# Routed experts with stationary copied weights, routing rows by Pool in the attention, first weight copies ahead of the last shared update, and another order of Pool's work in the last FFN

### What does this kernel compute?

```python
def _L2_ffn_ref(x, w1s, w2s, w3s, W1, W2, W3, Wg):      # 8 experts, 128 -> 512 -> 128
    def geglu(x, w1, w2, w3):
        return jax.nn.gelu(x @ w1, approximate=False) * (x @ w2) @ w3
    xf = x.reshape(-1, C)                                # 2048 tokens
    shared = geglu(xf, w1s, w2s, w3s)
    idx = jnp.argmax(xf @ Wg, axis=-1)
    final = jnp.zeros_like(xf)
    for e in range(N_EXPERTS):
        y = geglu(xf, W1[e], W2[e], W3[e])
        final = final + jnp.where((idx == e)[:, None], y, 0.0)
    return (shared + final).reshape(B, T, C)

def bitlinear(x, w, b):                                  # the fourth layer's FFN: bitlinear, gelu, bitlinear
    xq = act_quant(rmsnorm(x))                           # scale 127 / max|row|, rounded
    return jnp.einsum('bsd,fd->bsf', xq, weight_quant(w)) + b
...
x = x + _L2_xattn_ref(_layernorm(x), ctx_1024, ctx_1024, ...)
x = x + _L2_ffn_ref(_layernorm(x), ...)
x = x + _L3_xattn_ref(_layernorm(x), ctx_1024, ctx_1024, ...)
x = x + _L3_ffn_ref(_layernorm(x), ...)
```

### What was edited?

In the routed experts the token tile becomes the moving operand and 128x128 blocks of the weights the stationary one, so that the hidden layer comes out turned already: `pe_gT` and `copyT` go. The expert's W1 and W2 are first copied to fixed buffers, W1 by ScalarE and W2 by VectorE, each of which loads the expert's register. The 16 rows for the routing are written by Pool, chunk by chunk, in the attention; the columns of the first two chunks are made in the attention's last step; Pool's scatter waits for `pos` and no longer for `etab`; the first shared update comes later in VectorE's list. In the last FFN Pool's powers come earlier in its list, and the fourth chunk's rows later in those of VectorE, TensorE and ScalarE.

```diff
-DVE1 = once(..., "prefix_read", "route")
+DVE1 = once(..., "prefix_read", "pos", "route")
-        gT = ymask[:].rearrange("p u b d -> p u (b d)")
+        w1_now = ymask[:].rearrange("p u b d -> p u (b d)")
+        w2_now = ctx_in[:].rearrange("p u b d -> p u (b d)")
...
                 elif l == 1:
                     pool_rstd_chunk(pool, n, c)
+                    moe_rows_pool(pool, c)
...
+        def routed_first_weights(dve):
+            dve.wait_ge(s_dve1, DVE1["route"])
+            dve.wait_ge(s_w5e, 16 * len(loads5e))
+            for n in range(2):
+                dve_weights(dve, n, expert(dve, n))
...
-            for c in range(NC):
-                rstd_ready(dve, norm(st), c)
-                for b in range(c * CB, (c + 1) * CB):
-                    ins = dve.tensor_scalar(rowx[:, b, 0:P], x_sb[:, b, :], mv[:, b, 0:1], rstd[:, b:b + 1],
-                                            ALU.subtract, ALU.mult)
-                ins.then_inc(s_xn, 1)
...
             mul(4)
-            update(0)
...
-            dve.tensor_copy(pos[:], rs[:, 5, :])
+            dve.tensor_copy(pos[:], rs[:, 5, :]).then_inc(s_dve1, 1)
...
             dve.tensor_scalar(etab[:], tj, float(NE - 1), None, ALU.min).then_inc(s_dve1, 1)
+            update(0)
             for g in range(6, NC * FK):
                 mul(g)
-                if g % FK == 0:
+                if g > FK and g % FK == 0:
                     update(g // FK - 1)
+            routed_first_weights(dve)
             update(NC - 1)
+
+        def moe_columns_pe(pe, c):        # as columns(c) before
...
+        def moe_first_columns_pe(pe):     # the tail of attention_pe(pe, 1, ...), in its last step
+            for c in range(2):
+                moe_columns_pe(pe, c)
...
             def up(g):
...
+                if g < 2:
+                    pe.wait_ge(s_xup, past(upd(ST_ATT[1], B - 2 + g)))
...
-            columns(0)
-            columns(1)
             logits(0)
             up(0)
...
-        def pe_up(pe, n, e):
+        def pe_up(pe, n):
...
-            pe.matmul(bank[u][:], xs[:, u, :], wslice(e, 0, FF), start=True, stop=True)
-            pe.matmul(bank[2 + u][:], xs[:, u, :], wslice(e, FF, FF), start=True, stop=True).then_inc(s_h, 1)
-
-        def pe_gT(pe, n):
-            u = n % 2
-            pe.wait_ge(s_g, past(n))
-            pe.wait_ge(s_gt, past(n - 2))
-            for f in range(FK):
-                mm = pe.transpose(bank[4 + u][:, f * P:(f + 1) * P], gl[:, u, f * P:(f + 1) * P], ident)
-            mm.then_inc(s_gtp, 1)
+            for ps, w, ready, done in ((bank[u], w1_now, s_w1n, s_h), (bank[2 + u], w2_now, s_w2n, s_h2)):
+                pe.wait_ge(ready, past(n))
+                for f in range(FK):
+                    mm = pe.matmul(ps[:, f * P:(f + 1) * P], w[:, u, f * P:(f + 1) * P], xs[:, u, :], start=True, stop=True)
+                mm.then_inc(done, 1)
 
         def pe_down(pe, n, e):
-            pe.wait_ge(s_gt, past(n))
+            pe.wait_ge(s_g, past(n))
             pe.wait_ge(s_yo, past(n - 1))
             for f in range(FK):
-                mm = pe.matmul(bank[7][:, 0:P], gT[:, n % 2, f * P:(f + 1) * P], wslice(e, 2 * FF + f * P, P),
+                mm = pe.matmul(bank[7][:, 0:P], gl[:, n % 2, f * P:(f + 1) * P], wslice(e, 2 * FF + f * P, P),
                                start=(f == 0), stop=(f == FK - 1))
...
         def moe_pe(pe):
             pe.wait_ge(s_dve1, DVE1["route"])
             pe.wait_ge(s_w5e, 16 * len(loads5e))
+            e = {n: expert(pe, n) for n in range(2)}
             pe.wait_ge(s_sm, past(NC * FK - 1))
-            e = {n: expert(pe, n) for n in range(2)}
             pe_tileT(pe, 0)
             pe_tileT(pe, 1)
             moe_shared_down_pe(pe, NC - 1)
-            pe_up(pe, 0, e[0])
+            pe_up(pe, 0)
             pe.wait_ge(s_su, past(NC - 1))
-            for j in range(NX + 1):
+            for j in range(NX):
                 if j + 1 < NX:
-                    pe_up(pe, j + 1, e[j + 1])
+                    pe_up(pe, j + 1)
                 if j + 2 < NX:
                     pe_tileT(pe, j + 2)
-                if j > 0:
-                    pe_down(pe, j - 1, e.pop(j - 1))
+                pe_down(pe, j, e.pop(j))
                 if j + 2 < NX:
                     e[j + 2] = expert(pe, j + 2)
-                if j < NX:
-                    pe_gT(pe, j)
...
         def moe_act(act):
...
                 gelu(g)
+            act.wait_ge(s_dve1, DVE1["route"])
+            act.wait_ge(s_w5e, 16 * len(loads5e))
+            e = {n: expert(act, n) for n in range(2)}
+            for n in range(2):
+                act_weights(act, n, e.pop(n))
             act_tile(act, 0)
             act_tile(act, 1)
+            e[2] = expert(act, 2)
             act_gelu(act, 0)
             for j in range(NX - 1):
+                if j + 2 < NX:
+                    act_weights(act, j + 2, e.pop(j + 2))
                 act_gelu(act, j + 1)
                 if j + 2 < NX:
                     act_tile(act, j + 2)
+                if j + 3 < NX:
+                    e[j + 3] = expert(act, j + 3)
+
+        def act_weights(act, n, e):
+            act.wait_ge(s_h, past(n - 2))
+            act.activation(w1_now[:, n % 2, :], wslice(e, 0, FF), ACT.Copy).then_inc(s_w1n, 1)
+
+        def dve_weights(dve, n, e):
+            dve.wait_ge(s_h2, past(n - 2))
+            dve.tensor_copy(w2_now[:, n % 2, :], wslice(e, FF, FF)).then_inc(s_w2n, 1)
 
         def moe_dve(dve):
...
+            e = {2: expert(dve, 2)}
             mul(0)
-            mul(1)
-            copyT(0)
             for j in range(NX):
                 if j + 2 < NX:
-                    mul(j + 2)
+                    dve_weights(dve, j + 2, e.pop(j + 2))
+                if j + 1 < NX:
+                    mul(j + 1)
+                if j + 3 < NX:
+                    e[j + 3] = expert(dve, j + 3)
                 down(j)
-                if j + 1 < NX:
-                    copyT(j + 1)
...
+        def moe_rows_pool(pool, c):
+            pool.wait_ge(s_st, past(2 * (2 * (B + CB - 1) + 1) + 1))
+            for b in range(c * CB, (c + 1) * CB):
+                ins = pool.tensor_scalar(rowx[:, b, 0:P], x_sb[:, b, :], mv[:, b, 0:1], rstd[:, b:b + 1],
+                                         ALU.subtract, ALU.mult)
+            ins.then_inc(s_xn, 1)
+
         def moe_pool(pool):
-            pool.wait_ge(s_dve1, DVE1["route"])
+            pool.wait_ge(s_dve1, DVE1["pos"])
...
                         scales(quants.index(n))
                     if 0 <= n < B:
                         quant(n)
-                    if i == CB:
+                    if i == CB + 2:
                         rows_peak(3)
-                    if i == CB + 1:
+                    if i == CB + 3:
                         rows_scale(3)
...
-                if 1 < i // CB + 1 < NC and i % CB == 1:       # in bit_pe and in bit_act
+                if 1 < i // CB + 1 < NC and i % CB == 2:
...
             bit_pool_quant(pool, 2)
+            power(0)
             bit_pool_rows(pool, 3)
             bit_pool_residual(pool, 2)
-            power(0)
+            power(1)
             bit_pool_quant(pool, 3)
             bit_pool_residual(pool, 3)
-            for g in range(1, len(BIT_GROUPS)):
+            for g in range(2, len(BIT_GROUPS)):
                 power(g)
```

More of the change, by code:

```diff
@@ L148 @@
 DVE1 = once("sums", "ternary0", "bit_tern", "amax_col", "amax_row", "corr_terms", "corr_negmax", "corr_G", "corr_w",
-            "rolled_sb", "corr_out", "gmean", "t_bias", "onehot", "prefix_read", "route")
+            "rolled_sb", "corr_out", "gmean", "t_bias", "onehot", "prefix_read", "pos", "route")
 ACT1 = once("bit_copies", "kF", "corr_exp", "g1", "g2", "g3")
@@ L364, in build_program @@
         s_rl = [item("s_rl_even", 16), item("s_rl_odd", 16)]
-        s_xtp, s_xs, s_h, s_gl, s_g, s_gtp, s_gt, s_o, s_yo = (
-            item(f"s_moe_{k}") for k in ("xtp", "xs", "h", "gl", "g", "gtp", "gt", "o", "yo"))
+        s_w1n, s_w2n = item("s_moe_w1_copied"), item("s_moe_w2_copied")
+        s_xtp, s_xs, s_h, s_h2, s_gl, s_g, s_o, s_yo = (
+            item(f"s_moe_{k}") for k in ("xtp", "xs", "h", "h2", "gl", "g", "o", "yo"))
         s_bh, s_bb, s_bg, s_bsq, s_bms, s_bpw, s_bq, s_btp, s_bt, s_bo, s_bx = (
@@ L1693, in moe_route_dve @@
             dve.tensor_scalar(etab[:], tj, float(NE - 1), None, ALU.min).then_inc(s_dve1, 1)
+            update(0)
             for g in range(6, NC * FK):
                 mul(g)
-                if g % FK == 0:
+                if g > FK and g % FK == 0:
                     update(g // FK - 1)
+            routed_first_weights(dve)
             update(NC - 1)
+        def moe_columns_pe(pe, c):
+            t = tjob(ST_MOE, c)
+            pe.wait_ge(s_xn, past(t - NC))
+            pe.wait_ge(s_xT, past(t - 2))
+            for k in range(CB):
```

(39 more changed lines are left out.)

### Where does the old version spend its time?

How to read it: one execution, slowest core, us unless ns; L and a number is a source line. 1 busy time by engine, 2 the same in 40 slices (tenths; PEclk the granted TensorE clock), 3 DMA queues, 4 the chain that set the end, 5 groups by cost and what they waited for, 6 DMA issues and landing times.

```text
span 670.2 us, 14208 instructions
## 1 busy us (share of the span) xinstructions
PE 552.6 (82%) x5262; PEld 346.0 (52%) x5262; DVE 419.9 (63%) x1131; ACT 321.3 (48%) x552; POOL 159.2 (24%) x236
## 2 busy tenths in 40 slices
PE   4874899978888998659699799799997359999766
PEld 3863565667665222226466465476665125655334
DVE  5746779864666266758678444234444647898477
ACT  3553666745444453237467422212221137767876
POOL 3344311110201000340000004403323230455541
PEclk9987989968886799579899799989999578999879
DMA  6299920001379300087600660152110678100002
GB/s 176 71 243 284 212 75 28 2 1 50 101 165 239 90 0 0 23 162 126 141 28 29 208 196 27 49 97 56 43 43 28 157 134 142 38 29 2 1 1 63
DMA packets 46210, 59.70 MB, mean 89 GB/s; under 512 B 9056, under 2 KB 37088, under 8 KB 43840
## 3 DMA queue, kind: packets, MB, share of 16 engines
q1 hardware_dynamic: 42016, 48.03, 30.0%
q0 software_dynamic: 3168, 10.38, 6.5%
q10 hardware_dynamic: 960, 0.40, 0.2%
HBM read 38.91 MB, written 19.88 MB: 88 GB/s over the span
## 4 chain that ended last, share of the span: by engine, by line
PE 49%; DVE 21%; issue 11%; DMA 7%; ACT 6%; POOL 4%; SPq 1%; POOLq 0%; DVEq 0%; ACTq 0%
DVE negm L721 5%; PE chain_ps L695 5%; PE chain_ps L1786 3%; PE score_ps L657 3%; PE score_ps L1771 3%; PE prob_ps L1772 3%; PE prob_ps L677 3%; DMA qk_parts<-parts 3%; PE chain_ps L716 2%; PE prob_ps L1507 2%; PE prob_ps L469 2%; POOL rows_dram L1914 2%; PE prob_ps L682 2%; PE chain_ps L711 2%; DVE xn L1053 2%
## 5 line engine op out<-in xcount | busy, mean ns | idle before, releaser
L721 DVE TENSOR_REDUCE negm<-score_ps 128x8 f32<-128x1024 f32 x96 | 117.4, 1223 | 33.9 <-PE score_ps L657 32.4
L809 ACT ACTIVATE probs<-prob_ps 128x1024 f32<-128x1024 f32 x96 | 95.1, 1024 | 6.2 <-PE prob_ps L682 5.1
L1026 POOL TENSOR_TENSOR rstd<-vareps,neg_half 128x4 f32<-128x4 f32 x24 | 24.9, 1036 | 232.5 <-DVE vareps L778 232.5
L695 PE MATMUL chain_ps<-probs,v_in 128*18 128x128 f32 x1536 | 63.8, 285 | 0.7 <-ACT probs L809 0.6
L803 ACT ACTIVATE maxrows<-prob_ps 128x512 bf16<-128x512 bf16 x48 | 28.7, 597 | 44.9 <-PE prob_ps L667 44.9
L695 PEld LDWEIGHTS chain_ps<-probs,v_in 128*18 128x18 f32 x1536 | 35.0, 100 | 15.5 <-issue 7.6
L1819 ACT ACTIVATE tws<-score_ps 128x512 f32<-128x512 f32 x23 | 13.7, 597 | 58.9 <-PE prob_ps L1772 58.9
L1850 DVE TENSOR_TENSOR tws<-tws,prob_ps 128x512 f32<-128x512 f32 x23 | 15.8, 687 | 37.5 <-ACT tws L1819 37.5
L677 PE MATMUL prob_ps<-maxrows,selb 48*128 48x512 bf16 x192 | 39.1, 404 | 0.0
L1919 POOL DMA_INDIRECT y_dram<-yo,xr x23 | 21.9, 953 | 66.9 <-DVE yo L1862 66.9
L797 ACT ACTIVATE attT<-chain_ps 128x128 f32<-128x128 f32 x48 | 13.3, 278 | 40.0 <-PE chain_ps L711 40.0
(11 more groups left out here) (360 smaller groups left out, 1314.7 us busy)
## 6 DMA issues: line engine op xcount, KB each, us to landing
qk_parts<-parts SPq DMA_DIRECT2D x48, 192.0 KB, 5.2
wmoe<-qk_parts SPq DMA_DIRECT2D x48, 128.0 KB, 5.2
wmoe<-in_L_ffn_W SPq DMA_DIRECT2D x24, 256.0 KB, 5.9
v_rows<-wmoe SPq DMA_DIRECT2D x12, 432.0 KB, 6.4
v_in<-v_rows SPq DMA_DIRECT2D x12, 432.0 KB, 4.0
wmoe<-qk_parts POOLq DMA_DIRECT2D x24, 128.0 KB, 7.3
k_own<-qk_parts SPq DMA_DIRECT2D x24, 128.0 KB, 4.7
k_own<-qk_parts POOLq DMA_DIRECT2D x12, 128.0 KB, 6.6
```

The source lines that it names most:

```text
L695: mm = pe.matmul(chain_of(n)[OW * j:OW * j + 18, pair * P:(pair + 1) * P], w, probs[:, pair, half * 512 + j * P:half * 512 + (j + 1) * P], ...
L721: dve.tensor_reduce(negm[:, n % 2, pair, :], score_ps[:].rearrange("p f (h k) -> p (f h) k", h=GH), AX.X, ALU.max, negate=True).then_inc(s ...
L809: act.activation(probs[:, pair, :], prob_ps[pair][:].rearrange("p f n -> p (f n)"), ACT.Exp, scale=float(1 / np.sqrt(HD))).then_inc(s_exp, 1)
L1026: pool.tensor_tensor(rstd[:, cs], vareps[:, cs], neg_half[:, 0:CB], ALU.pow).then_inc(s_rstd, 1)
```

### What were the times without the change?

| what | value |
| --- | --- |
| time, median of 3 | 671.23 us |
| profiled execution: its own time / its span | 672.14 us / 670.2 us |
| busy share of the span: PE, DVE, ACT, POOL | 82%, 63%, 48%, 24% |
| the attention's last residual update (L762) ends | 377.64 us |
| Pool's first and last scatter of rows (L1914) start | 409.50, 428.60 us |
| the first tile's transpose (L1764) starts; PE idle before it | 433.73 us; 3.16 us |
| last shared down matmuls (L1750 x32) | 434.88 us, 6.12 us long |
| the first routed matmul (L1771) starts | 440.83 us |
| the last routed result (L1862) starts, and its length | 516.87 us, 0.29 us |
| four transposes of one tile (L1779), one 128x128 transpose (L1764) | 0.60 us, 0.27 us |
| one tile on ACT: gelu (L1819), tile copy (L1814) | 0.60, 0.27 us |
| one tile on DVE: product (L1850), copy of the transposed (L1855), result (L1862) | 0.69, 0.69, 0.28 us |
| Pool, four normalised rows (L2139); one power (L1026) | 3.13 us; 1.06 us |
| granted clock 378.5 to 388, 388 to 433, 433 to 441, 441 to 517 us | 0.50, 0.99 to 1.00, 0.57, 1.00 |

### What was predicted before the run?

The prediction took TensorE to bound the routed loop. Its terms, minus 11 (loop), 4 (front), 1.5 (scatter and registers) and 3.5 (last FFN), summed to minus 20 us, giving 651 us, range 644 to 659.

### What happened to the run time?

Change in run time: -2.8%.

The changed kernel takes 651.25 us (median of 6 runs, 645.18 to 654.22) against 670.66 us beside it: a ratio of 0.972, 95% interval 0.9678 to 0.9762. The profiled execution took 647.71 us with a span of 645.9 us, at a mean granted clock of 0.893 (before 672.14, 670.2 and 0.875). Medians in us count every execution; ratios and intervals leave out those more than 1.5% above the fastest of their kernel, so the two can differ by some us.

A forecast was written before the change was run, and what follows sets the result against it.

The forecast's parts named there:

- The first term: Routed loop: 23 tiles at 2.78 us, about 64 us; 65 us expected where 76.3 was before, minus 11.
- The pitch of a tile: Routed loop on TensorE: one tile falls from 3.16 us to 1.78 + 0.89 + 0.11 = 2.78 us.
- The whole loop: First routed matmul to last result, drain included: 65 us instead of 76.3, minus 11.
- The new copies: Routed loop: ScalarE 0.60, VectorE at most 0.69 us per tile; both near 1.5 to 1.7, below 2.78.
- the feared register loads: Loads on ScalarE and VectorE stall each tile until its pitch passes 4.1 us, about 680 us; chance of slower 0.03.
- the step that failed: Before the first routed tile: scatter starts with `pos`, registers load earlier; minus 1.5 us together, as PE idled 3.16 for rows.
- The front: Routing stage's start: two chunks' columns made in the attention, first shared matmul near 379 instead of 383.27, minus 4 us.
- The last FFN: Last FFN: with Pool's power first, quantising starts 4 us earlier, then ScalarE sets the pace; minus 3.5 us.

### Why the prediction held, and the step of it that did not

The forecast was 651 us and 651.25 was measured (647.55 when the kernel was run again). The main cause is the one it named: TensorE bounds the routed loop, and each of the 23 tiles lost four transposes on it: a tile takes 2.79 us instead of 3.16, and the loop fell by 9.5 us, the largest of the stages' gains. With the routed experts changed alone the kernel took 658.78 us against 669.5, and the loop 66.4 us instead of 76.0; with the four transposes put back into the changed kernel, and nothing else, the loop went from 66.5 to 75.2 us.

That the sum met the time is in part luck. In the pair of traces the loop gave 9.5 us (11 said), the stretch from the attention to the loop 8.8 (5.5 said), the last FFN 4.1 (3.5 said), and the way from the loop to the fourth attention 1.5 (nothing said), some 24 us together, while the medians lie 19.4 apart and executions of the changed kernel reach from 645.18 to 654.22 us. The first term was too large, the others too small, and several of these microseconds are the clock's.

- **The pitch of a tile.** The prediction took 2.78 us from 1.78 for sixteen short weight blocks, 0.89 for W3 and 0.11 for a transpose; 2.79 was measured. It priced the new blocks by the W3 step of before, which already had their form, and that is why it came out. The Trainium skill ("TensorE: Matmul & The Clock Gate", section "LDWEIGHTS (loading the stationary operand)") prices a weight load by its columns, about columns / 1.2 in ns; for 128 columns that is an estimate of 107 ns. The trace fits it: a step, one load beside one matmul, is 0.89 / 8 = 0.111 us. Loads are busy for 48.96 and matmuls for 49.31 of 50 us.
- **The whole loop.** 65 us was said, minus 11; 66.5 came, minus 9.5. The difference is one tile: from 444.83 to 451.97 two tiles take 7.14 us instead of 5.58. TensorE waits there for the seventh tile's rows, whose load is issued at 441.78, right behind six loads of keys for the next attention, and lands 5.8 us later:

```profile
447.64 0.33 PE L1774 MATMUL chain_ps<-cst,xr 128*128 128x128 f32 x1 [0.85 <-DMA xr<-rows_dram]
```

- **The new copies.** The copies of W1 and W2 were priced at 0.60 us on ScalarE and at most 0.69 on VectorE, and both engines said to stay below the pitch. They took 0.63 and 0.42 us, and the two engines were busy for 24.95 and 22.27 of 50 us; in the loop the feared register loads show as idle gaps of 0.37 to 0.52 us ahead of ScalarE's copy. At the loop's start the copies and loads are on the path, as the step that failed shows. The Trainium skill ("VectorE: DVE Perf Modes", section "Why PSUM operands drop a tier") says that an fp32 operand in PSUM keeps VectorE at its plain rate, as the doubled mode needs both read ports of SBUF. The rows fit: 0.42 us for 512 columns from SBUF, 0.69 for the PSUM copy that went.
- **The front.** By the rows written on Pool and the columns made in the attention, the first shared matmul was forecast near 379, 4 us earlier, and came at 378.18: 0.65 us after the attention's last update instead of 5.63, so 5.0 us earlier. Pool's last rows were forecast to end near 383, before they are wanted, and ended at 382.89, with their transposes at 384.73. The stage from the attention to the loop became 63.19 - 54.36 = 8.8 us shorter, 5.5 of it forecast. Of the 3.8 us beside the earlier start, 0.9 belong to the register loads of the next point and most of the rest to the clock. From the first shared matmul to the last shared product eight traces took 46.62 to 50.51 us for the same work of TensorE, 46.62 to 48.33 with the changed front and 47.41 to 50.51 without; whether the front helps the clock there is not shown. The timed runs give the front less than its stage: alone, 2.3 us of medians (interval of the ratio 0.9919 to 1.0017), and putting it back cost the changed kernel 5.0 us. The attention ahead took from 76.35 to 88.39 us in the eight traces, by a DMA wait and the clock after it, and shows no price of Pool's rows. How much of the 5.0 us arrives in the time is open between those two results.
- **The step that failed: an earlier scatter and earlier register loads, "minus 1.5 together, since PE idled 3.16 us for the scattered rows".** That idle time did not end on the rows. Of the 3.16 us, 1.36 passed before the last shared product was done (431.93), and the rows landed 1.06 us before the transpose (the chain of waits before: start, us, what):

```profile
430.93 1.74 DMA xr<-rows_dram
432.67 1.06 issue
433.73 0.46 PE chain_ps L1764
```

TensorE's two register loads stood in its list behind the product, and the transpose came 1.80 us after it. With the front changed alone the scatter came earlier but the loads stayed there, and it was 1.77 us. The routed experts' part moves the loads ahead of the product: alone it brought 0.93 us, now with a wait for the rows, and the whole change 0.05. What counts for the time is when the shared down matmuls behind this transpose start. With the loads behind the product that is 2.67 us after it, whether the scatter is late (the last FFN changed alone) or early (the front alone); with the loads ahead it is 1.77 us with a late scatter (the front put back) and 1.76 with an early one (the whole change). So the register loads gave 0.9 us and the earlier scatter nothing. (The kernel before took 2.95, its two transposes 0.45 us long at the lower clock instead of 0.30.) Behind the transpose, ScalarE now loads registers and copies the first two W1 before it copies the tile, and TensorE waits for that:

```profile
426.66 1.15 ACT L1861 ACTIVATE ymask<-wmoe 128x512 f32 x2 [0.88 <-issue]
...
428.12 0.30 PE L1774 MATMUL chain_ps<-cst,xr 128*128 128x128 f32 x1 [1.24 <-ACT xs L1816]
...
428.26 3.80 PE L1760 MATMUL prob_ps<-wmoe,tbuf 128*128 128x128 f32 x32
```

- **Not forecast: the clock.** The last shared down matmuls ran at a granted 0.57 before and at 1.00 in the changed kernel's first trace, 5.95 and 3.63 us from their first to the first routed matmul. That is 2.3 us, but not a sure gain: in a second trace of the same kernel it was 4.88 us at 0.72. The 1.5 us between the loop and the fourth attention go with the clock as well: over the last 11 to 13 us of that stretch it was 0.95 in the changed kernel's two traces and 0.77 before.
- **The last FFN.** 3.5 us was said; the stage lost 4.1, and this part alone took 665.46 us against 669.5. ScalarE did not give it back later.

Run alone, the three parts gave 10.7, 2.3 and 4.0 us by the medians, 17.1 together, where 20 was said and the whole change gave 19.4.

### What carries over to other kernels?

Price a swap of moving and stationary operand by a step of the same kernel that already has the new form; the columns that stream do not change, and what counts is which transposes and copies the new layout makes needless. Ask of the bounding engine what stands in its own list between a wait and its next work: two register loads held TensorE 1.8 us here while the trace called it "issue". Then ask what holds it next: moving them gave 0.9 us, as ScalarE's copies came behind. A stage that becomes 9 us shorter in one trace is not yet 9 us of time: part of it was the clock, and the attention ahead of it differs by more from trace to trace.

### What did the runs show of the hardware?

- Two register loads on TensorE behind a wait held the next matmul by about 1.8 us in three traces (1.77, 1.78 and 1.80 us from the product's end to the transpose; 0.05 with the loads ahead of the wait). On ScalarE the engine idled 0.88 us ahead of its first copy, where the chain of waits names the line of the register loads from 425.24 to 426.50; between its later copies gaps of 0.37 to 0.52 us are all that shows.
- TensorE kept 0.111 us for each fp32 block of 128 columns with a fresh weight load for every one, matmuls busy for 49.31 and weight loads for 48.96 of 50 us.
- In seven of eight traces TensorE waited 4.0 to 5.4 us for a DMA in the third attention. The next batch then took 4.15 us in four of them, 5.5 and 6.6 us in two (granted 0.72 and 0.57), and in one the next two took 7.20 and 6.60 us (0.50 and 0.57). Those last two batches make 5.5 us in one execution, and Pool, which has new work in that program's attention, is idle in them.
